# Row-pair tiles of 32x32 dealt between three parts of the scores, and the products of the largest tile made earlier

## The chip, the cores and the metric

The kernel runs on all 8 cores of one Trainium2 chip. Each core works on one batch element, one group of four image chunks and one group of rows; the cores exchange nothing. The metric is the device time of the slowest core in microseconds (us): 1750.81 us is the median of three runs of the kernel before (1740.78 to 1777.7).

## The reference

A pre-normalised channel attention over an image of 2 x 192 x 256 x 256: group normalisation, a 1x1 convolution to q, k and v, a depthwise 3x3 convolution of all three, scores between channels (per head, summed over pixels), softmax, and a projection that is added to x.

```python
x = x + _L0_conv_ref(_gn(x), qkv_w, dw_w, proj_w, temperature)
# _L0_conv_ref(x, ...):
qkv = jnp.einsum('oc,bchw->bohw', qkv_w, x)
qkv = jax.lax.conv_general_dilated(qkv, dw_w, window_strides=(1, 1), padding='SAME',
          feature_group_count=3 * c, dimension_numbers=('NCHW', 'OIHW', 'NCHW'))
q, k, v = jnp.split(qkv, 3, axis=1)
q = q.reshape(b, HEADS, c, -1)           # the same for k and v
q = _l2norm(q); k = _l2norm(k)
attn = jnp.einsum('bhcn,bhdn->bhcd', q, k) * temperature
attn = jax.nn.softmax(attn, axis=-1)
out = jnp.einsum('bhcd,bhdn->bhcn', attn, v).reshape(b, c, h, w)
out = jnp.einsum('oc,bchw->bohw', proj_w, out)
```

## The kernel before, in words

The image's 256 rows are eight chunks of 32 rows. Row r of every chunk is worked on at once: a "set" of rows holds row r of all chunks. Stage 1 goes through 32 rows (r = 0 to 31) and makes q and k, convolves them and sums the scores. Stage 2 goes through this core's 16 rows again for v, applies the attention and projects. Every engine has its own program, written out in order by hand; semaphores tie them together. Nothing reorders it.

The q and k channels lie in four tiles: **k0** (128 channels, 8 chunks, 2048 elements to a partition), **q0** and **k_rest** (1024 elements each), and **q_rest** (the last 64 channels of q, for two rows at once, hence "row pair"). Step r of stage 1, on each engine:

- **TensorE** (by_pixels): first_conv makes the 1x1 convolution of a later set into two PSUM banks (L501 with the first 128 input channels, L506 with the other 64), one group of two fills at a time; between the groups to_pixels transposes the convolved row r (L565) through two other banks; then make_scores adds 16 matmuls of row r to the scores of the 8 heads (L573). In every odd step convolve_row_pair follows: the 3x3 convolution of q_rest for the next two rows, as 144 products of 32x32 tiles with diagonal matrices (L525), into the banks that the fills and the transposes use. The profile counts two records for each of these fp32 matmuls, one for a transpose.
- **ScalarE** (take_step): takes the fills out of PSUM (take_u, L803), the transposed pixels (take_pixels, L826) and, in odd steps, the row pair (take_row_pair, L833); sums squares for the norms (square, L846); and makes the first two or three of the nine tap products of a later row (product, L876): product 0 straight into the accumulator, products 1 and 2 into product_mem.
- **GpSimd** issues the DMAs that add product_mem to the accumulator (add_products, L421). A next product waits until the one ahead of it has been added, since they share the buffer.
- **VectorE** adds the other taps (L1139): six of k0, seven of q0 and seven of k_rest for each row, 20 instructions. Tap 3 of k0 waits for the third product's addition.
- **SyncE** loads x sets into two buffers (load_set) when the fills of an older set have been made.

Even steps have 8 fills (groups 0 to 3); odd steps begin with the two fills of q_rest and have 10 (groups 0 to 4). take_step makes products of row r+3 (0 and 1) and, of row r+2, the third one of k0.

Of the kernel before, what the change touches and what calls it, by code (L numbers as in the profile page):

```python
# [26 lines left out]
HEADS, HC = 8, 24  # L27
CHUNKS = 8
ROWS1 = H // CHUNKS
# [138 lines left out]
def conv_preact_core(nc, x_img, x_k, x_v, x_own, w_qkv_t, taps_in, proj_in, temperature, ident_in, group_avg_in, group_sel_in,  # L168
# [22 lines left out]
    with ExitStack() as ctx:  # L191
# [224 lines left out]
        @block.gpsimd  # L416
        def _(pool):
            def add_product(m, r, n):

                pool.wait_ge(product_made[m], made(m, r, n))  # L420
                pool.dma_start(conv_of(m, r), product_of[m], accum_op=ALU.add).then_inc(product_added[m], DMA)  # L421

            def add_products(tiles, r):
                for n in range(1, max(PRODUCTS[m] for m in tiles)):
                    for m in tiles:
                        if n < products(m, r):
                            add_product(m, r, n)

            def add_out(r):

                pool.wait_ge(late_evac, late_index["projected", r, 3] + (5 if r == LAST_ROW else 1))
                if r == 0:
                    pool.wait_ge(input_copied, DMA * ROWS2)
                pool.dma_start(out[:, r], result[:, r % 2], accum_op=ALU.add).then_inc(out_stored[r % 2], DMA)

            for r in range(1, ROWS1):
                add_products(["q0", "k_rest", "k0"] if r >= 3 else DVE_TILES, r)
# [13 lines left out]
        def _(pe):  # L451
# [77 lines left out]

            def convolve_row_pair(r):  # L530


                if r == 0:
                    pe.wait_ge(diag_made, 1)
                pe.wait_ge(u_evac, filled["u"])
                if "small" in filled:
                    pe.wait_ge(small_evac, filled["small"])
                tap_tiles(r, False, 0, 0, start=True)
                tap_tiles(r, False, 1, 2).then_inc(pair_half, 1)
                pe.wait_ge(pair_half, r // 2 + 1)  # L540
                tap_tiles(r, True, None, 1, stop=True).then_inc(pair_ready, 1)
                pairs["u"] = pairs["small"] = r // 2 + 1

# [23 lines left out]

            def make_scores(r):
                pe.wait_ge(small_evac, max(small_index["k_rest", r, 1], small_index["q_rest", r - r % 2, 1]) + 1)
                for h in range(HEADS):  # L570
                    heads = slice(HC * h, HC * (h + 1))
                    for half in range(2):
# [4 lines left out]
                                       skip_group_check=True)  # L577
                mm.then_inc(scores_done, 1)

            def by_pixels(r, fills):  # L580
# [21 lines left out]
            for r in range(ROWS1):  # L602
# [4 lines left out]
                if r == 0:  # L607
                    convolve_row_pair(r)
                if r == 2:
# [159 lines left out]
        def _(act):  # L769
# [135 lines left out]

            def take_step(r, fills):

                groups = fill_groups(r, fills)
                ahead = r + 3 < ROWS1
                take_u(groups[0])  # L910
# [4 lines left out]
                square("k0", r, 1)  # L915
                take_u(groups[2])
                take_pixels("q0", r, (0, 1))
                if r + 2 < ROWS1:
                    end_products(DVE_TILES, r + 2)
                if r % 2 == 0:  # L920
# [3 lines left out]
                    take_u(groups[4])  # L924
                    square("q0", r)
                    square("k_rest", r)
                    if ahead:
                        product("k0", r + 3, 0)
                    square("q_rest", r)
                else:  # L930
                    take_u(groups[3])
# [4 lines left out]
                    if ahead:  # L936
                        product("k0", r + 3, 0)
                if ahead:
                    product("q0", r + 3, 0)
                    product("q0", r + 3, 1)  # L940
                if r % 2 and r + 1 < ROWS1:
                    take_row_pair(r + 1)
                if ahead:
                    product("k_rest", r + 3, 0)
                    product("k_rest", r + 3, 1)
                    product("k0", r + 3, 1)
                if r + 2 >= ROWS1:
                    begin_products(STAGE2, r + 3 - ROWS1)

            for r in range(ROWS1):  # L950
                if r:
                    take_step(r - 1, step_fills1[r])
                else:
# [41 lines left out]

            take_step(ROWS1 - 1, step_fills2[0])

# [309 lines left out]
```

## Time and profile before

| | before |
|---|---|
| median of three runs | 1750.81 us |
| the profiled execution | 1746.01 us |
| its span on the slowest core (core 2; the others 1714.3 to 1742.4) | 1744.1 us |
| TensorE matmul busy | 1364.5 us (78%) |
| VectorE busy | 1519.4 us (87%) |
| ScalarE busy | 1111.0 us (64%) |
| mean granted TensorE clock, core 2 | 0.913 |
| share of the chain that ended last: TensorE / ScalarE / DMA / issue / VectorE | 57 / 16 / 12 / 9 / 6% |

The profile is of the slowest core. PE is TensorE's matmuls and PEld its weight loads, DVE is VectorE, ACT ScalarE, POOL GpSimd. Time is in us from the span's start. "Idle before" is the time for which an engine stood still just before an instruction, with what released it; "issue" means that no semaphore shows a reason. Stage 1 lies between about 160 and 1300 us. The granted clock is a share of 2.4 GHz: 1.00, or 0.50, which is 1.2 GHz.

### The profile page before, as it was taken

Reading aid. Unit: us, or ns where it says so; the run is one execution under the profiler, and the core shown is the slowest. Engines: PE = TensorE matmul, PEld = TensorE weight load, DVE = VectorE, ACT = ScalarE, POOL = GpSimd, SP = SyncE. Lnnn points to the kernel's source line nnn. Section 1 sums busy time; section 2 is a strip of 40 time slices with the busy share of each in tenths; the row PEclk is TensorE's granted clock in tenths of the full one; section 3 lists DMA queues with packets and bytes.
Section 4 is the critical chain, followed back from the end, with each engine's and each line's share of the span. In section 5 each row is a group of like instructions: output and inputs, shape, how many; then the busy total and the mean of one; then the engine's idle time right before and its main releaser. Section 6 shows DMA issues by size and latency. Waiting matters only on the chain.

```text
span 1744.1 us, 34032 instructions; the slowest of 8 cores (1714.3 to 1744.1 us)
## 1 busy us (share of the span) xinstructions
PE 1364.5 (78%) x14488; PEld 773.4 (44%) x14488; DVE 1519.4 (87%) x1135; ACT 1111.0 (64%) x2383; POOL 148.0 (8%) x175
## 2 busy tenths in 40 slices
PE   0003988798788888888988987988788599999996
PEld 0002234445444444544544454445443365666576
DVE  5786888898898898898988988988979979999993
ACT  0000558879779869779778787797575354565641
POOL 0000000100100011001001011000000010111100
PEclk9999989899989989999988898898898688999998
DMA  9997457566576576666675575665645367888763
GB/s 306 345 346 251 133 130 189 121 160 161 137 166 136 138 177 139 152 176 145 146 182 132 141 179 123 165 136 131 164 125 120 96 166 164 178 198 190 182 117 66
DMA packets 44808, 288.15 MB, mean 165 GB/s; under 512 B 7920, under 2 KB 9072, under 8 KB 25200
## 3 DMA queue, kind: packets, MB, share of 16 engines
q0 software_dynamic: 24336, 132.66, 38.8%
q1 hardware_dynamic: 20320, 153.31, 26.8%
q8 instruction: 114, 1.87, 0.4%
q14 instruction: 38, 0.31, 0.1%
HBM read 147.00 MB, written 25.18 MB: 99 GB/s over the span
## 4 chain that ended last, share of the span: by engine, by line
PE 57%; ACT 16%; DMA 12%; issue 9%; DVE 6%; SPq 0%; ACTq 0%; POOLq 0%; POOL 0%; DVEq 0%
PE psum L501 19%; PE psum L506 10%; DMA u_mem<-x_img 6%; PE psum L525 6%; PE psum L565 5%; ACT junk L846 4%; PE psum L573 4%; ACT product_mem L876 4%; PE psum L676 3%; PE psum L659 3%; PE psum L644 3%; ACT u_mem L803 2%; DMA result<-product_mem 2%; DMA conv_mem<-product_mem 2%; DVE result L1139 2%
## 5 line engine op out<-in xcount | busy, mean ns | idle before, releaser
L1139 DVE SCALAR_TENSOR_TENSOR conv_mem<-u_mem,taps,conv_mem 128x1024 f32<-128x1024 f32 (+1 forms) x599 | 947.8, 1656 | 80.3 <-DMA conv_mem<-product_mem 74.9
L501 PE MATMUL psum<-x_ring,w_main 128*128 128x512 f32 (+1 forms) x1104 | 464.4, 670 | 139.1 <-ACT u_mem L803 118.3
L803 ACT ACTIVATE u_mem<-psum,u_bias 128x512 f32<-128x512 f32 x382 | 241.6, 687 | 142.2 <-PE psum L506 135.4
L1139 DVE SCALAR_TENSOR_TENSOR result<-u_mem,taps,result 128x1024 f32<-128x1024 f32 (+1 forms) x146 | 254.3, 1777 | 50.8 <-DMA result<-product_mem 38.7
L501 PEld LDWEIGHTS psum<-x_ring,w_main 128*128 128x128 f32 (+1 forms) x1104 | 143.4, 179 | 323.7 <-ACT u_mem L803 178.6
L506 PE MATMUL psum<-x_ring,w_rest 64*128 64x512 f32 (+1 forms) x1104 | 244.9, 656 | 0.0
L876 ACT ACTIVATE product_mem<-u_mem,taps 128x2048 f32<-128x2048 f32 (+1 forms) x153 | 238.0, 1576 | 2.3 <-DMA result<-product_mem 1.2
L421 POOL DMA_DIRECT2D conv_mem<-product_mem x107 | 92.2, 862 | 1131.1 <-ACT product_mem L876 1116.9
L573 PE MATMUL psum<-qk_mem 128*96 128x192 f32 x1024 | 175.2, 330 | 11.1 <-ACT qk_mem L826 11.1
L573 PEld LDWEIGHTS psum<-qk_mem 128*96 128x96 f32 x1024 | 164.7, 164 | 28.8 <-ACT qk_mem L826 14.6
L846 ACT ACTIVATE junk<-conv_mem 128x256 f32<-128x256 f32 x416 | 168.2, 421 | 1.4 <-ACT junk L846 0.4
L826 ACT ACTIVATE qk_mem<-psum 128x512 f32<-128x512 f32 x288 | 156.3, 602 | 11.5 <-PE psum L565 11.5
L525 PE MATMUL psum<-u_mem,diag 32*32 32x256 f32 x4608 | 120.4, 434 | 44.2 <-issue 41.5
L1048 DVE BATCH_NORM_STATS2 qk_mem<-u_mem 128x6 f32<-128x512 f32 x192 | 116.1, 678 | 35.8 <-DMA u_mem<-x_img 35.7
L506 PEld LDWEIGHTS psum<-x_ring,w_rest 64*128 64x128 f32 (+1 forms) x1104 | 60.4, 168 | 185.5 <-issue 185.5
L876 ACT ACTIVATE conv_mem<-u_mem,taps 128x1024 f32<-128x1024 f32 (+1 forms) x87 | 127.1, 1472 | 0.0
L565 PEld LDWEIGHTS psum<-ident,conv_mem 128*128 128x128 f32 x832 | 89.1, 141 | 81.0 <-issue 68.6
L454 PE MATMUL psum<-gn,conv_mem 128*128 128x2 f32 x2 | 0.6, 348 | 157.8 <-DMA edge_mask<-edge_mask_in 157.8
L565 PE MATMUL psum<-ident,conv_mem 128*128 128x128 f32 x832 | 113.5, 279 | 3.8 <-ACT qk_mem L826 3.1
L525 PEld LDWEIGHTS psum<-u_mem,diag 32*32 32x32 f32 x4608 | 71.0, 109 | 86.1 <-issue 58.5
L833 ACT ACTIVATE conv_mem<-psum 128x256 f32<-128x256 f32 x64 | 19.4, 390 | 136.6 <-PE psum L525 136.6
L889 ACT ACTIVATE gn<-gn 128x2 f32<-128x2 f32 x1 | 0.2, 203 | 158.2 <-DVE gn L1069 158.2
(122 smaller groups left out, 1266.4 us busy)
## 6 DMA issues: line engine op xcount, KB each, us to landing
conv_mem<-product_mem POOLq DMA_DIRECT2D x53, 1024.0 KB, 7.9
x_ring<-x_k SPq DMA_DIRECT2D x34, 1536.0 KB, 8.2
u_mem<-x_img SPq DMA_DIRECT2D x23, 2048.0 KB, 19.4
conv_mem<-product_mem POOLq DMA_DIRECT2D x54, 512.0 KB, 7.5
x_ring<-x_v SPq DMA_DIRECT2D x18, 1536.0 KB, 7.7
result<-product_mem POOLq DMA_DIRECT2D x20, 1024.0 KB, 8.1
out_dram<-x_own SPq DMA_DIRECT2D x16, 768.0 KB, 11.1
out_dram<-result POOLq DMA_DIRECT2D x16, 768.0 KB, 12.3
```

What stands on the lines that cost most here:

```text
L421: pool.dma_start(conv_of(m, r), product_of[m], accum_op=ALU.add).then_inc(product_added[m], DMA)
L501: pe.matmul(to, w_main[:, col:col + width], x_ring[:, x_set % 2, s:s + 3:2, :], start=True, stop=False)
L506: mm = pe.matmul(to, w_rest[rows, col:col + width], x_ring[rows, x_set % 2, slot:slot + 2, :], start=False, stop=True)
L525: mm = pe.matmul(psum[GROUP * s:GROUP * (s + 1), bank, 0:W], diag[rows, 3 * dy + dx, :], u["q_rest"][rows, (r // 2 + over) % U_RING["q_res ...
L565: mm = pe.transpose(to, conv_of(m, r)[:, s, P * half:P * (half + 1)], ident[:, :])
L573: mm = pe.matmul(psum[0:LQ, 4 + h // 2, LK * (h % 2):LK * (h % 2 + 1)], q_t[:, r % 2, half, heads, :].rearrange("p c s -> p (c s)"), k_t[: ...
L803: ins = act.activation(rows, bank, ACT.Identity, bias=u_bias[:, i:i + 1])
L826: act.activation(to, bank, ACT.Identity).then_inc(small_evac, 1)
L846: ins = act.activation(junk[:, s % 4, :], conv_of(m, r)[:, s, :], ACT.Square, accum_out=sq_part[:, slot, at:at + 1])
L876: act.activation(to, u[m][:, g % 4, :, n:n + W], ACT.Identity, scale=taps[:, i, n:n + 1]).then_inc(product_made[m], 1)
L1048: ins = dve.bn_stats(bn[:, at, :], gn_in[k % GN_RING][:, BN * j:BN * (j + 1)])
L1139: dve.scalar_tensor_tensor(acc, u[m][:, (g + dy) % 4, :, dx:dx + W], taps[:, i, k:k + 1], acc, ALU.mult, ALU.add).then_inc(taps_done[m], 1)
```

## The change

1. **Row pair.** In odd steps make_scores and convolve_row_pair alternate: three heads of the scores, the first 48 of the 144 tile products, three heads, the next 48, the last two heads, the last 48. The waits on PSUM that stood ahead of the tiles now stand behind the first three heads; the semaphore that the scores are done now follows the second third. At r = 0 the three parts follow one another as before.
2. **k0's products.** Product 1 of k0 (row r+3) is made directly behind product 0, ahead of the other tiles and of the row pair; it stood at the end of the step. Product 2 of k0 (row r+2) is made behind the first two transposes of the step; it stood behind those of q0. The DMAs of k0 move with them, and so GpSimd's queue has the order k0, q0, k_rest at every row.
3. **ScalarE's order.** The squares of k0 each move one place later. At the end of an even step the two fills of q_rest of the next, odd step are taken ahead of the squares of k_rest and q_rest and of the products of q0 and k_rest (`take_u(after)`); they were taken at the beginning of the odd step.

No computation is added or removed; SyncE's and VectorE's programs are the same.

```diff
+            def convolve_row_pair(r, part):
+                if part == 0:
+                    if r == 0:
+                        pe.wait_ge(diag_made, 1)
+                    pe.wait_ge(u_evac, filled["u"])
+                    if "small" in filled:
+                        pe.wait_ge(small_evac, filled["small"])
+                    tap_tiles(r, False, 0, 0, start=True)
+                elif part == 1:
+                    tap_tiles(r, False, 1, 2).then_inc(pair_half, 1)
+                else:
+                    pe.wait_ge(pair_half, r // 2 + 1)
+                    tap_tiles(r, True, None, 1, stop=True).then_inc(pair_ready, 1)
+                    pairs["u"] = pairs["small"] = r // 2 + 1
...
-                make_scores(r)
                 if r % 2 and r + 1 < ROWS1:
-                    convolve_row_pair(r + 1)
+                    make_scores(r, range(0, 3))
+                    convolve_row_pair(r + 1, 0)
+                    make_scores(r, range(3, 6))
+                    convolve_row_pair(r + 1, 1)
+                    make_scores(r, range(6, 8))
+                    convolve_row_pair(r + 1, 2)
+                else:
+                    make_scores(r)
...
                 take_pixels("k0", r, (0, 1))
-                square("k0", r, 0)
+                if r + 2 < ROWS1:
+                    end_products(DVE_TILES, r + 2)
                 take_u(groups[1])
...
                     take_u(groups[4])
-                    square("q0", r)
-                    square("k_rest", r)
                     if ahead:
                         product("k0", r + 3, 0)
+                        product("k0", r + 3, 1)
+                    square("q0", r)
+                    take_u(after)
+                    square("k_rest", r)
                     square("q_rest", r)
+                    if ahead:
+                        begin_products(("q0", "k_rest"), r + 3)
```

TensorE at the end of an odd step of stage 1, before (L573 scores, L525 tiles of the row pair, L501 and L506 the first fills of the next step):

```order
L573 MATMUL psum<-qk_mem 96x192 x16
L525 MATMUL psum<-u_mem,diag 32x256 x144
L501 MATMUL psum<-x_ring,w_main 128x512 x2
L506 MATMUL psum<-x_ring,w_rest 128x512 x2
L565 MATMUL psum<-ident,conv_mem 128x128 x8
```

and in the changed kernel (L577 is the scores, L568 the transposes):

```order
L577 MATMUL psum<-qk_mem 96x192 x6
L525 MATMUL psum<-u_mem,diag 32x256 x48
L577 MATMUL psum<-qk_mem 96x192 x6
L525 MATMUL psum<-u_mem,diag 32x256 x48
L577 MATMUL psum<-qk_mem 96x192 x4
L525 MATMUL psum<-u_mem,diag 32x256 x48
L501 MATMUL psum<-x_ring,w_main 128x512 x2
L506 MATMUL psum<-x_ring,w_rest 128x512 x2
```

The same 16 and 144 matmuls stand in six runs instead of two.

ScalarE from the last fills of an even step into the odd step that follows, before (L803 takes fills, L846 squares, L876 products, L826 pixels):

```order
L803 ACTIVATE u_mem<-psum,u_bias 128x2x256 x2
L846 ACTIVATE junk,sq_part<-result 128x256 x4
L846 ACTIVATE junk,sq_part<-logits_mem 128x256 x4
L876 ACTIVATE result<-u_mem,taps 128x2048
L846 ACTIVATE junk,sq_part<-conv_mem 128x256 x4
L876 ACTIVATE result<-u_mem,taps 128x1024
L876 ACTIVATE product_mem<-u_mem,taps 128x1024
L876 ACTIVATE logits_mem<-u_mem,taps 128x1024
L876 ACTIVATE product_mem<-u_mem,taps 128x1024
L876 ACTIVATE product_mem<-u_mem,taps 128x2048
L803 ACTIVATE u_mem<-psum,u_bias 128x2x256 x2
L826 ACTIVATE qk_mem<-psum 128x128x4 x2
```

and in the changed kernel (L815, L858, L888 and L838 in the same roles):

```order
L815 ACTIVATE u_mem<-psum,u_bias 128x2x256 x2
L888 ACTIVATE result<-u_mem,taps 128x2048
L888 ACTIVATE product_mem<-u_mem,taps 128x2048
L858 ACTIVATE junk,sq_part<-result 128x256 x4
L815 ACTIVATE u_mem<-psum,u_bias 128x2x256 x2
L858 ACTIVATE junk,sq_part<-logits_mem 128x256 x4
L858 ACTIVATE junk,sq_part<-conv_mem 128x256 x4
L888 ACTIVATE result<-u_mem,taps 128x1024
L888 ACTIVATE product_mem<-u_mem,taps 128x1024
L888 ACTIVATE logits_mem<-u_mem,taps 128x1024
L888 ACTIVATE product_mem<-u_mem,taps 128x1024
L838 ACTIVATE qk_mem<-psum 128x128x4 x2
```

The second taking of fills, the one of the next step, stands behind the squares of q0 instead of behind all products, and both large products (128x2048) have moved to the front.

## Rows read from the trace of the kernel before

**Rows 1.** The chain of waits (start us, us, what): scores ahead of row pairs.
```profile
294.13 5.37 PE psum L573 x32
...
1243.71 5.37 PE psum L573 x32
```
**Rows 2.** Waits from 368 to 1249 us: total us, times, longest us.
```profile
DVE conv_mem L1139 <- DMA conv_mem<-product_mem: 64.7, 17, 8.0
...
ACT conv_mem L833 <- PE psum L525: 111.9, 13, 9.6
...
PE psum L525 <- issue: 32.3, 14, 2.9
```
**Rows 3.** Timeline: VectorE and GpSimd at the end of one row's taps (start us, us).
```profile
703.80 30.41 DVE L1139 SCALAR_TENSOR_TENSOR conv_mem<-u_mem,taps,conv_mem 128x2048 f32<-128x2048 f32 x20
...
734.50 0.86 POOL L421 DMA_DIRECT2D conv_mem<-product_mem  x1 [11.95 <-ACT product_mem L876]
...
742.17 28.02 DVE L1139 SCALAR_TENSOR_TENSOR conv_mem<-u_mem,taps,conv_mem 128x2048 f32<-128x2048 f32 x18 [7.96 <-DMA conv_mem<-product_mem]
```
**Rows 4.** Timeline of TensorE around one row pair, up to the next odd step.
```profile
699.97 5.44 PE L573 MATMUL psum<-qk_mem 128*96 128x192 f32 x32
705.34 2.81 PE L525 MATMUL psum<-u_mem,diag 32*32 32x256 f32 x134
709.20 3.42 PE L525 MATMUL psum<-u_mem,diag 32*32 32x256 f32 x128 [1.06 <-issue]
714.85 1.15 PE L525 MATMUL psum<-u_mem,diag 32*32 32x256 f32 x26 [2.23 <-issue]
717.03 3.75 PE L501 MATMUL psum<-x_ring,w_main 128*128 128x512 f32 x4 [1.03 <-ACT conv_mem L833]
...
723.11 1.98 PE L501 MATMUL psum<-x_ring,w_main 128*128 128x512 f32 x4
...
745.30 1.09 PE L565 MATMUL psum<-ident,conv_mem 128*128 128x128 f32 x8
...
751.70 3.78 PE L501 MATMUL psum<-x_ring,w_main 128*128 128x512 f32 x4 [5.30 <-ACT u_mem L803]
```
**Rows 5.** Timeline of TensorE at other row pairs: fills behind the tiles, and one run of tiles.
```profile
311.45 3.78 PE L501 MATMUL psum<-x_ring,w_main 128*128 128x512 f32 x4
...
377.75 1.96 PE L501 MATMUL psum<-x_ring,w_main 128*128 128x512 f32 x4 [0.92 <-ACT conv_mem L833]
...
773.61 5.51 PE L525 MATMUL psum<-u_mem,diag 32*32 32x256 f32 x249
...
1261.40 3.39 PE L501 MATMUL psum<-x_ring,w_main 128*128 128x512 f32 x4 [0.92 <-ACT conv_mem L833]
```
**Rows 6.** Stretches of 1 us: PE, PEld, DVE, ACT, POOL busy; clock; DMA share; GB/s.
```profile
711.00:712.00 1.00, 1.00 (x67) 0.68 (x36) 1.00 (x2) 0.00 (x0) 0.00 (x0) 1.00 1.07 213
...
715.00:716.00 1.00, 1.00 (x26) 0.12 (x22) 1.00 (x2) 0.00 (x0) 0.00 (x0) 0.50 0.00 0
```
**Rows 7.** Timeline of ScalarE from a row pair into the following odd step.
```profile
705.83 1.15 ACT L876 ACTIVATE product_mem<-u_mem,taps 128x1024 f32<-128x1024 f32 x1
...
716.22 1.21 ACT L833 ACTIVATE conv_mem<-psum 128x256 f32<-128x256 f32 x4 [9.24 <-PE psum L525]
...
722.36 1.26 ACT L803 ACTIVATE u_mem<-psum,u_bias 128x512 f32<-128x512 f32 x2 [0.97 <-PE psum L506]
...
732.19 2.02 ACT L876 ACTIVATE product_mem<-u_mem,taps 128x2048 f32<-128x2048 f32 x1
...
736.88 1.27 ACT L803 ACTIVATE u_mem<-psum,u_bias 128x512 f32<-128x512 f32 x2
...
739.82 0.42 ACT L846 ACTIVATE junk<-logits_mem 128x256 f32<-128x256 f32 x1
...
750.98 1.24 ACT L803 ACTIVATE u_mem<-psum,u_bias 128x512 f32<-128x512 f32 x2
...
756.78 1.26 ACT L803 ACTIVATE u_mem<-psum,u_bias 128x512 f32<-128x512 f32 x2 [2.01 <-PE psum L506]
```

More of the change, by code:

```diff
@@ L436, in _ @@
             for r in range(1, ROWS1):
-                add_products(["q0", "k_rest", "k0"] if r >= 3 else DVE_TILES, r)
+                add_products(DVE_TILES, r)
             add_products(STAGE2, 1)
@@ L528, in tap_tiles @@
                 return mm
[L530 to L542, printed above, removed]
+            def convolve_row_pair(r, part):
[12 more added lines that the diff above has]
+                    pairs["u"] = pairs["small"] = r // 2 + 1
             def convolved(m, r):
@@ L566, in to_pixels, with make_scores @@
                     mm.then_inc(small_ready, 1)
-            def make_scores(r):
-                pe.wait_ge(small_evac, max(small_index["k_rest", r, 1], small_index["q_rest", r - r % 2, 1]) + 1)
-                for h in range(HEADS):
+            def make_scores(r, heads_of=range(HEADS)):
+                if 0 in heads_of:
+                    pe.wait_ge(small_evac, max(small_index["k_rest", r, 1], small_index["q_rest", r - r % 2, 1]) + 1)
+                for h in heads_of:
                     heads = slice(HC * h, HC * (h + 1))
@@ L577, in make_scores @@
                                        skip_group_check=True)
-                mm.then_inc(scores_done, 1)
+                if HEADS - 1 in heads_of:
+                    mm.then_inc(scores_done, 1)
             def by_pixels(r, fills):
@@ L607, in _ @@
                 if r == 0:
-                    convolve_row_pair(r)
+                    for part in range(3):
+                        convolve_row_pair(r, part)
                 if r == 2:
@@ L904, in _, with take_step @@
             take_u(first_fills1[n + 6:])
-            def take_step(r, fills):
+            def take_step(r, fills, after):
                 groups = fill_groups(r, fills)
                 ahead = r + 3 < ROWS1
-                take_u(groups[0])
+                if r == 0 or r % 2 == 0:
+                    take_u(groups[0])
                 take_pixels("k0", r, (0, 1))
-                square("k0", r, 0)
+                if r + 2 < ROWS1:
+                    end_products(DVE_TILES, r + 2)
                 take_u(groups[1])
                 take_pixels("k0", r, (2, 3))
-                square("k0", r, 1)
+                square("k0", r, 0)
                 take_u(groups[2])
                 take_pixels("q0", r, (0, 1))
-                if r + 2 < ROWS1:
-                    end_products(DVE_TILES, r + 2)
+                square("k0", r, 1)
                 if r % 2 == 0:
@@ L937, in take_step @@
                         product("k0", r + 3, 0)
[L938 to L946, printed above, removed]
+                        product("k0", r + 3, 1)
+                        product("q0", r + 3, 0)
+                        product("q0", r + 3, 1)
+                    if r + 1 < ROWS1:
+                        take_row_pair(r + 1)
+                    if ahead:
+                        product("k_rest", r + 3, 0)
+                        product("k_rest", r + 3, 1)
                 if r + 2 >= ROWS1:
@@ L994, in exps @@
                 ins.then_inc(exps_ready, 1)
-            take_step(ROWS1 - 1, step_fills2[0])
+            take_step(ROWS1 - 1, step_fills2[0], [])
             act.wait_ge(sums_ready, 1)
```

2 lines of the change are left out of this document (1 added, 1 removed).

## The prediction

> **What bounds the kernel now.** I read the chain of waits first. Stage 1 repeats itself once for every two rows: the scores ahead of a row pair begin at 294.13 us and, fourteen pairs later, at 1243.71 [rows 1], so a pair of steps takes 67.8 us. There are fifteen such pairs, because a row pair stands at the end of the odd steps 1 to 29. The change touches nothing outside stage 1 and what feeds it.
>
> VectorE looks like the bound, with 87% busy in the table of the profile. The stage says otherwise. It does the 20 instructions of a row in 30.41 us and then stands for 7.96 us until k0's last addition lands [rows 3]; two rows without a wait would be 60.8 us, seven less than the period. VectorE has 6% of the chain, TensorE and ScalarE 73%. So the loop goes through these two, and VectorE's wait is what is left over. That is the first choice in this text, and a rival below turns on it.
>
> In the loop I look for idle time of both. ScalarE's largest wait is for the row pair: 111.9 us in 13 pairs, 8.6 us each [rows 2]. TensorE has then made 16 score matmuls in 5.4 us, and its 288 tile records take from 705.34 to 716.00 [rows 4]. Undisturbed they run at 22.1 ns each: 249 of them in 5.51 us [rows 5], which would be 6.4 us for 288. The rest are pauses with no semaphore behind them (32.3 us in 14 pauses, 2.3 us each [rows 2]), and a lower clock after them: 1.00 at 711 us, 0.50 at 715 us [rows 6], and then 44 ns a record for the last 26 [rows 4]. The clock, now 1.2 instead of 2.4 GHz, is still low in the fills that follow: 3.75 us for four records that take 1.98 us in the next group [rows 4]. So it is in twelve of the fifteen pairs, from 311.45 to 1261.40; three are like the 1.96 us at 377.75 [rows 5].
>
> What the pauses are decides the case. Two of them in one row pair stand exactly 128 records apart [rows 4]. A record is a weight load and a matmul, so that is 256 instructions. The reading that I choose: instructions arrive in blocks of 256, and a block that is worked off faster than the next arrives ends in a pause. From the rows a block takes 128 x 22.1 ns + 2.3 = 5.1 us to arrive. The Trainium skill, "Runtime: NRT & Kernel Launch", section "Instruction fetch mechanics", has the same block (16 KiB, 256 instructions) but calls its crossing mostly hidden; the trace agrees with the size and, for these short tiles, not with the hiding. By the page's sentence alone the pauses would be something else and the first term below would be nothing.
>
> **The change, part by part.** T is the time at which ScalarE begins to take the row pair, S the start of the scores.
>
> *(a) Dealing out, pauses.* Before: ScalarE has finished its last product at 706.98 [rows 7], 7.0 us after S at 699.97 [rows 4], and waits 8.6 us: T = S + 15.6. Now a block of 128 records holds 12 or 8 score records of 170 ns (5.44 us / 32 [rows 4]) among tiles: 12 and 116 take 4.6 us, a pause of 0.5; 8 and 120 take 4.0, a pause of 1.1. By where blocks can begin, the first falls into a pair with a chance of 0.6 and the second with 0.57, together 0.9 us. Scores 5.4, tiles 6.4, pauses 0.9, handing over 0.2 (716.00 to 716.22): T = S + 12.9, **2.7 us less**. Bounds: no pause at all, 3.6; pauses as long as before, 1.3. ScalarE has work until S + 9.0 now, with k0's product 1 (2.0 us) ahead of the row pair, so it still waits for TensorE and the whole gain counts.
>
> *(b) The clock after it.* Without a stop of two microseconds there is nothing like what preceded the fall at 715 us, and I take the clock as full. From the take-over at 716.22 ScalarE got the next fills at 722.36 [rows 7]: 0.8 us to the start of L501, 3.75 for it, 1.6 for L506. At the full clock that is 0.8 + 1.98 + about 1.1 = 3.9 instead of 6.1. ScalarE is ready by then, with 1.2 + 2.1 us of work left behind the row pair; it had 2.0 more, k0's product 1, which the three fast pairs felt (5.2 us). So 2.2 us in twelve pairs and 1.3 in three, **2.0 us**. Bounds: 0 if the clock still falls, 2.2.
>
> *(c) k0's products.* The third product stood at 732.19 [rows 7], its addition was issued at 734.50 and VectorE went on at 742.17, 7.7 us later [rows 3]. Made behind the first pixels it comes that much earlier. I cost this at nothing gained: VectorE is not in the loop, so its wait moves. In its place four squares (1.8 us) come later where a product of 2.0 us comes earlier, **0.3 us more** in the even step with its waits for transposes (bounds 0 and 0.6). The product now needs the addition of k0's product 1 landed; that is issued at about S + 7 and is wanted at T + 6, 12 us later, against 7.7. GpSimd issues k0 first, as ScalarE makes it first; q0 and k_rest wait in that queue for nothing new, as k0 is made ahead of them in both steps.
>
> *(d) The early taking.* Before, TensorE stood 5.30 us at the end of an even step [rows 4] while ScalarE worked from 736.88 to 750.98 without idling [rows 7], and then ScalarE waited 2.01 us at 756.78 for fills made at the low clock [rows 7]. Now ScalarE reaches `take_u(after)` at 736.88 + 2.9 + two products of 2.0 = 743.8, but TensorE has its fills ready only at about 745.2, ahead of the transposes at 745.30 [rows 4]: a new wait of 1.4 us. Behind it are the squares and the products of q0 and k_rest, and VectorE, which has them a row ahead. TensorE gets one group of fills further (3 us) and then stands again, for the transposes' banks, until ScalarE takes pixels; its clock falls as before. ScalarE's work there is the same, so I leave about 0.9 us of the old wait: **0.3 us more**. Bounds: 0.5 less, if the old wait goes and half the new, and 1.5 more, if both stay.
>
> *(e) Six runs instead of two.* Scores to tiles costs TensorE nothing visible: 705.41 to 705.34 [rows 4]. From tiles to anything else the only price is the 0.22 us of handing over. The four added turns cost 0 to 0.2 us each; I take 0.1, as one direction shows none: **0.4 us more**. The Trainium skill, "TensorEngine Tiling (Array Packing)", section "Key Properties", says that changing the tiling mode drains TensorE, which speaks against this change; it gives no price, and without the drain the sum would be 0.4 us a pair better.
>
> Sum for a pair: -2.7 - 2.0 + 0.3 + 0.3 + 0.4 = -3.7 us, a period of 64.1, still above VectorE's 60.8. Fifteen pairs: -55.5 us. Against the profiled execution of 1746.0 us (span 1744.1 and 1.9 around it; 4.8 below the median of 1750.8): **1690 us**.
>
> **The rivals.**
>
> *Pauses and clock stay.* If the pauses aren't the arrival of blocks but something that these tiles meet each time, the row pair has them in any cut, a pair gains 1.3 us at most in (a), the clock may fall as before, and (c) to (e) cost 1.0: 0.3 us a pair, 1741 us; with the clock full 2.3 us, 1711 us. For it: no row names the cause, and the first of the two pauses was 1.06, so the time of a block varies. Against it: the distance of 128. It is also the case in which the change doesn't do what it says.
>
> *VectorE's wait was the loop after all.* If the early third product lets everything run at VectorE's pace, the period is 60.8: 15 x 7.0 = 105 us, 1641 us. For it: VectorE's 8 us wait is of the size of the excess. Against it: ScalarE and TensorE would have to lose 7 us, more than (a) and (b) hold together.
>
> *Slower: the clock falls inside the dealt stretch.* Then the scores, full-size work that now runs at 2.4 GHz, run at half: 5.4 us more; tiles at 44 ns instead of 22 cost 6.3 more, while the pauses go. T = S + 5.4 x 2 + 12.7 + 0.2 = 23.7, 8.1 us more than before; (b) gains nothing and (c) to (e) cost 1.0: 9.1 x 15 = 137 us, 1883 us. It decides from the point where it happens in 3.7 / (3.7 + 9.1) = 29% of the pairs. Against it: 249 tiles in a row ran at the full pace for 5.5 us [rows 5].
>
> **How the numbers follow.** Forecast 0.58, pauses and clock stay 0.27, VectorE's pace 0.09, slower 0.06. The forecast's own range, with no pauses, free turns and the good end of (c) and (d) (5.8 us a pair) to pauses as long as before, is 1659 to 1711 us. The range of 8 in 10 adds most of the first rival and leaves out VectorE's pace and the slow case: 1655 to 1736. Faster by over 2%, about what a measurement of this kernel can tell from no change, means under 1715.8 us: 0.58 + 0.09 = 0.67. The first rival is within 2%: 0.27. Slower: 0.06.
>
> **What would show it.** In the profile of the changed kernel: (a) idle "issue" ahead of L525 near 0.9 us a pair instead of 2.5, and ScalarE's wait for the row pair near 4 us instead of 8.6; (b) the first fills behind the tiles at 1.98 us; (c) VectorE still waiting about 3 us a pair; (d) a wait of 1 to 1.5 us at the early taking; the scores of odd steps 64 us apart. A period at 61 with VectorE busy throughout would be the second rival; a granted clock of 0.50 at the second part of the scores the third. I am wrong if pauses stand behind 128 records whatever is dealt between them.

## The result and the profile after

The changed kernel takes 1741.45 us (median of 20 runs, 1726.49 to 1747.18); the kernel before, in 20 runs, 1748.33. The ratio is 0.996, 95% interval 0.9943 to 0.9977: some 7 us less, where the forecast was 56 us and the range ended at 1736. Some executions run longer at a lower granted clock on some cores: the ratios here leave them out and the medians don't, and of one profile below, the changed kernel with the late load, whose cores 2 and 3 had 0.89 against 0.93, core 1 is read instead of the slowest.

| | before | after |
|---|---|---|
| the profiled execution, its span | 1746.0, 1744.1 us | 1742.05, 1740.1 us (core 2) |
| TensorE, VectorE, ScalarE busy | 1364.5, 1519.4, 1111.0 us | 1343.8, 1519.7, 1111.1 us |
| first, last scores of odd steps | 294.13, 1243.71 us | 298.33, 1248.45 us |
| from the last of these to the end | 500.4 us | 491.7 us |

The chain of waits after (start us, us, what) has the scores of the first and of the fifteenth pair, which answer to [rows 1]:

```profile
298.33 2.12 PE psum L577 x12
...
1248.45 2.12 PE psum L577 x12
```

Fourteen periods are 950.1 us, 67.9 each, as before: on the slowest core stage 1 has gained nothing at all. Core 2 is the slowest in both profiles, and of the changed kernel's cores it has the longest period; the mean over the eight cores falls from 67.43 to 66.87 us, and their last scores of an odd step begin 5 us earlier. What core 2 gained stands behind these scores, for the most part where nothing was changed: in the three stretches of 50 us from 1344 us the granted clock was 0.66, 0.81 and 0.89 before, and in those from 1348 us it is 0.73, 1.00 and 1.00. The waits from 368 to 1249 us (total us, times, longest us) say what moved, two of the kernel before and then the changed kernel:

```profile
PE psum L501 <- ACT u_mem L803: 69.0, 19, 5.6
...
ACT u_mem L803 <- PE psum L506: 32.9, 22, 2.7
```

```profile
PE psum L568 <- ACT qk_mem L838: 76.8, 26, 5.7
ACT u_mem L815 <- PE psum L506: 69.4, 38, 4.7
ACT conv_mem L845 <- PE psum L525: 69.1, 13, 10.0
...
DVE conv_mem L1155 <- DMA conv_mem<-product_mem: 61.0, 20, 8.7
...
DVE result L1155 <- DMA result<-product_mem: 23.1, 9, 7.5
...
PE psum L525 <- issue: 18.4, 10, 3.3
...
PE psum L501 <- issue: 3.5, 1, 3.5
```

ScalarE waits 69.1 us for the row pair instead of 111.9, and the pauses inside the tiles are 18.4 us instead of 32.3 [rows 2]. But ScalarE's waits for fills have grown from 32.9 to 69.4 us, nearly by what was saved, and TensorE stands as long as before, now at the transposes (L568) instead of at the fills (L501).

I cut each period into four parts at instructions of the timelines: S, the first scores of the odd step; T, ScalarE's first instruction on the row pair; G, its next taking of fills; E, the first scores of the even step. Means over the fourteen whole pairs, us, for every kernel of this study (each on its slowest core, but for the one named above):

| kernel | S to T | T to G | G to E | E to next S | period |
|---|---|---|---|---|---|
| before | 15.49 | 6.10 | 14.70 | 31.54 | 67.83 |
| after | 14.36 | 4.94 | 14.89 | 33.67 | 67.87 |
| no early taking | 13.97 | 4.95 | 14.89 | 31.70 | 65.51 |
| dealing only | 13.73 | 5.36 | 15.05 | 32.02 | 66.16 |
| no dealing | 14.80 | 5.22 | 15.20 | 34.07 | 69.30 |
| k0's product behind | 13.39 | 5.30 | 23.14 | 34.01 | 75.84 |
| late load, no early taking | 12.07 | 4.28 | 14.88 | 31.58 | 62.82 |
| before with the late load | 13.13 | 5.39 | 16.19 | 33.17 | 67.88 |
| after with the late load | 12.07 | 4.19 | 14.89 | 33.96 | 65.10 |
| late load, no early taking, no dealing | 12.85 | 4.89 | 15.23 | 32.07 | 65.05 |
| late load, no early taking, clock kept | 12.39 | 4.54 | 14.89 | 30.74 | 62.57 |

So the change saves 1.1 us from S to T, 1.2 from T to G, and gives 0.2 back from G to E and 2.1 from E to the next S. As means over the eight cores it saves 1.9 and 1.2, and gives back 0.2 and 2.3.

Two things in the timelines asked for experiments. **The early taking**: ScalarE (start us, us, what, idle before) at the second fills of an odd step and at the end of the even step that follows,

```profile
704.51 1.27 ACT L815 ACTIVATE u_mem<-psum,u_bias 128x512 f32<-128x512 f32 x2 [1.77 <-PE psum L506]
...
758.83 1.27 ACT L815 ACTIVATE u_mem<-psum,u_bias 128x512 f32<-128x512 f32 x2 [1.95 <-PE psum L506]
```

and TensorE ahead of the first of them, in the same columns:

```profile
696.71 1.97 PE L568 MATMUL psum<-ident,conv_mem 128*128 128x128 f32 x8 [5.55 <-ACT qk_mem L838]
699.66 3.75 PE L501 MATMUL psum<-x_ring,w_main 128*128 128x512 f32 x4 [0.98 <-ACT u_mem L815]
```

ScalarE waits twice in a pair of steps now: 1.95 us at `take_u(after)`, whose fills stand behind the even step's scores (758.83), and 1.77 us at the odd step's next fills (704.51), as 2.01 before [rows 7]; the means of fourteen pairs are 1.97 for the first, and 2.17 against 2.07 for the second. Behind `take_u(after)` TensorE does the fills of q_rest and one more group, then stands 5.55 us for the transposes' banks and makes the next fills at half speed (3.75 us for four records, as in [rows 4]).

**Pauses that come and go**: one row pair with them and one without, TensorE,

```profile
712.13 2.19 PE L577 MATMUL psum<-qk_mem 128*96 128x192 f32 x12
714.26 2.13 PE L525 MATMUL psum<-u_mem,diag 32*32 32x256 f32 x96
716.31 2.19 PE L577 MATMUL psum<-qk_mem 128*96 128x192 f32 x12
718.43 1.34 PE L525 MATMUL psum<-u_mem,diag 32*32 32x256 f32 x46
721.09 1.38 PE L525 MATMUL psum<-u_mem,diag 32*32 32x256 f32 x50 [1.32 <-issue]
722.41 1.54 PE L577 MATMUL psum<-qk_mem 128*96 128x192 f32 x8
723.88 1.91 PE L525 MATMUL psum<-u_mem,diag 32*32 32x256 f32 x70
728.66 1.15 PE L525 MATMUL psum<-u_mem,diag 32*32 32x256 f32 x26 [2.87 <-issue]
730.84 3.51 PE L501 MATMUL psum<-x_ring,w_main 128*128 128x512 f32 x4 [1.03 <-ACT conv_mem L845]
...
932.74 2.13 PE L525 MATMUL psum<-u_mem,diag 32*32 32x256 f32 x96
935.79 1.95 PE L501 MATMUL psum<-x_ring,w_main 128*128 128x512 f32 x4 [0.93 <-ACT conv_mem L845]
```

Between the two pauses stand 50 + 8 + 70 = 128 records, scores and tiles together: the boundary is one of instructions, whatever they are. But the block that took 4.7 us to work off (721.09 to 725.79) was followed by a pause of 2.9, so the next took 7.6 us to come, not 5.1; and four pairs (858 to 1118 us) have no pause at all, 12.07 us from S to T, the fills at full speed (1.95 us) and a period of 64.84, nearly the 64.1 of the forecast, the early taking's loss included. Where the blocks begin has a part in it. The first pause of a pair stands 13 records earlier from one pair to the next (at records 218, 205, 192, 179, 166 and 153 behind S, and at 216, 203 and 190 in the last three), and the pairs between, the ninth to the twelfth, have no pause on any of the eight cores, nor in the runs below without the early taking and, but for 0.2 us on one core, with k0's product behind. What runs beside the tiles has the other part. The same transfers are issued at the two row pairs, but land later at the one with pauses (transfer, KB, us from issue to landing), 711 to 732 and then 921 to 942 us:

```profile
x_ring<-x_k SPq DMA_DIRECT2D x1, 1536.0 KB, 8.7
conv_mem<-product_mem POOLq DMA_DIRECT2D x1, 1024.0 KB, 9.2
out_dram<-x_own SPq DMA_DIRECT2D x1, 768.0 KB, 10.2
...
x_ring<-x_k SPq DMA_DIRECT2D x1, 1536.0 KB, 6.1
conv_mem<-product_mem POOLq DMA_DIRECT2D x1, 1024.0 KB, 7.4
...
out_dram<-x_own SPq DMA_DIRECT2D x1, 768.0 KB, 7.6
```

SyncE issues the load of x and the copy behind it 0.2 and 0.5 us after S, because the odd step's fills are then made. And the page counts the instruction blocks as a DMA queue of their own (packets, MB, share):

```profile
q8 instruction: 114, 1.87, 0.4%
```

TensorE's 14488 matmuls and 14488 weight loads are 113.2 blocks of 256, so these 114 packets of 16 KB are TensorE's program (with the 14944 matmuls of the last run below, 116.75 blocks, there are 117). In the pair at 712 they move 6.4 and 14.1 us after S (found in stretches of 0.25 us), 2.2 to 2.6 us ahead of the end of each pause. So it is in the kernel before: the 131 pauses of over 0.3 us in the tiles of its eight cores end 2.2 to 2.8 us after such a packet. The packets share the DMA engines with 2.25 MB that start at S.

### The profile page after: what moved, and what is told of

The parts are those of the page before. It is cut to its first block, busy times and chain, and to the rows that moved or that the text cites. A ratio compares the mean times of both kernels' runs of the same rounds, so it can differ in the third digit from the quotient of the medians.

```text
span 1740.1 us, 34032 instructions; the slowest of 8 cores (1708.9 to 1740.1 us)
## 1 busy us (share of the span) xinstructions
PE 1343.8 (77%) x14488; PEld 762.2 (44%) x14488; DVE 1519.7 (87%) x1135; ACT 1111.1 (64%) x2383; POOL 148.0 (9%) x175
## 3 DMA queue, kind: packets, MB, share of 16 engines
q1 hardware_dynamic: 20320, 153.31, 26.2%
## 4 chain that ended last, share of the span: by engine, by line
PE 59%; ACT 14%; DVE 10%; DMA 9%; issue 7%; SPq 1%; ACTq 0%; POOLq 0%; POOL 0%; DVEq 0%
PE psum L501 20%; PE psum L506 10%; PE psum L577 9%; PE psum L525 6%; DMA u_mem<-x_img 6%; PE psum L568 5%; DVE conv_mem L1155 5%; ACT product_mem L888 4%; DVE qk_mem L1064 2%; ACT junk L858 2%; ACT qk_mem L838 2%; PE psum L656 2%; PE psum L671 2%; ACT u_mem L815 2%; PE psum L688 2%
## 5 line engine op out<-in xcount | busy, mean ns | idle before, releaser
L1155 DVE SCALAR_TENSOR_TENSOR conv_mem<-u_mem,taps,conv_mem 128x1024 f32<-128x1024 f32 (+1 forms) x599 | 947.7, 1655 | 80.9 <-DMA conv_mem<-product_mem 75.5
L501 PE MATMUL psum<-x_ring,w_main 128*128 128x512 f32 (+1 forms) x1104 | 447.7, 652 | 75.7 <-ACT u_mem L815 52.2
L815 ACT ACTIVATE u_mem<-psum,u_bias 128x512 f32<-128x512 f32 x382 | 242.2, 690 | 182.4 <-PE psum L506 179.0
L501 PEld LDWEIGHTS psum<-x_ring,w_main 128*128 128x128 f32 (+1 forms) x1104 | 138.7, 174 | 254.6 <-issue 126.0
L888 ACT ACTIVATE product_mem<-u_mem,taps 128x2048 f32<-128x2048 f32 (+1 forms) x153 | 240.9, 1575 | 0.0
L506 PE MATMUL psum<-x_ring,w_rest 64*128 64x512 f32 (+1 forms) x1104 | 240.6, 646 | 0.0
L577 PE MATMUL psum<-qk_mem 128*96 128x192 f32 x1024 | 181.6, 331 | 13.3 <-ACT qk_mem L838 11.1
L577 PEld LDWEIGHTS psum<-qk_mem 128*96 128x96 f32 x1024 | 161.3, 163 | 43.4 <-issue 28.7
L568 PE MATMUL psum<-ident,conv_mem 128*128 128x128 f32 x832 | 123.2, 295 | 66.6 <-ACT qk_mem L838 66.6
L858 ACT ACTIVATE junk<-conv_mem 128x256 f32<-128x256 f32 x416 | 168.3, 423 | 1.5
L838 ACT ACTIVATE qk_mem<-psum 128x512 f32<-128x512 f32 x288 | 156.3, 601 | 14.6 <-PE psum L568 14.6
L568 PEld LDWEIGHTS psum<-ident,conv_mem 128*128 128x128 f32 x832 | 97.0, 150 | 146.2 <-ACT qk_mem L838 71.9
L506 PEld LDWEIGHTS psum<-x_ring,w_rest 64*128 64x128 f32 (+1 forms) x1104 | 58.7, 164 | 176.9 <-issue 176.9
L525 PE MATMUL psum<-u_mem,diag 32*32 32x256 f32 x4608 | 111.7, 395 | 29.4 <-issue 27.8
L888 ACT ACTIVATE conv_mem<-u_mem,taps 128x1024 f32<-128x1024 f32 (+1 forms) x87 | 128.4, 1475 | 0.0
L525 PEld LDWEIGHTS psum<-u_mem,diag 32*32 32x32 f32 x4608 | 64.4, 104 | 64.7 <-issue 47.6
L1155 DVE SCALAR_TENSOR_TENSOR logits_mem<-u_mem,taps,logits_mem 128x1024 f32<-128x1024 f32 x70 | 89.5, 1279 | 2.0 <-DMA logits_mem<-product_mem 2.0
```

The lines of the kernel that those rows point to most:

```text
L501: pe.matmul(to, w_main[:, col:col + width], x_ring[:, x_set % 2, s:s + 3:2, :], start=True, stop=False)
L506: mm = pe.matmul(to, w_rest[rows, col:col + width], x_ring[rows, x_set % 2, slot:slot + 2, :], start=False, stop=True)
L525: mm = pe.matmul(psum[GROUP * s:GROUP * (s + 1), bank, 0:W], diag[rows, 3 * dy + dx, :], u["q_rest"][rows, (r // 2 + over) % U_RING["q_res ...
L568: mm = pe.transpose(to, conv_of(m, r)[:, s, P * half:P * (half + 1)], ident[:, :])
L577: mm = pe.matmul(psum[0:LQ, 4 + h // 2, LK * (h % 2):LK * (h % 2 + 1)], q_t[:, r % 2, half, heads, :].rearrange("p c s -> p (c s)"), k_t[: ...
L815: ins = act.activation(rows, bank, ACT.Identity, bias=u_bias[:, i:i + 1])
```

## The experiments

**No early taking.** The changed kernel, `take_u(after)` left out; the fills are taken at the beginning of the odd step.

```diff
-                if r == 0 or r % 2 == 0:
-                    take_u(groups[0])
+                take_u(groups[0])
...
-                    take_u(after)
```

> The changed kernel, but the fills of q_rest are taken at the beginning of the odd step again (no take_u(after)); all else as changed. Theory A, the early taking costs: the time from the even step's scores to the next odd step's scores, 33.7 us in the changed kernel and 31.5 before, returns to about 31.5, and the whole kernel gains 2.1 us in 15 pairs, 32 us: about 1710 us, 0.978 of the kernel before. Rival, the 2.1 us come from k0's products standing earlier in both steps: the stretch stays at 33.5 and the time at about 1741 us.

Measured: 1719.85 us, 0.978 (0.970 to 0.986). E to next S is 31.70 us, as before the change. ScalarE's wait for fills, from 368 to 1249 us:

```profile
ACT u_mem L815 <- PE psum L506: 43.2, 26, 5.7
```

That is 26.2 us less in 13 pairs, 2.0 a pair: the wait at the early taking is what was added to the loop. TensorE stands as long as ever (68.4 us in 14 waits for u_mem). The early taking costs 0.018, some 32 us.

**Dealing only.** The kernel before with part 1 of the change alone; k0's products and ScalarE's order as before.

```diff
-                make_scores(r)
                 if r % 2 and r + 1 < ROWS1:
-                    convolve_row_pair(r + 1)
+                    make_scores(r, range(0, 3))
+                    convolve_row_pair(r + 1, 0)
+                    make_scores(r, range(3, 6))
...
```

> The kernel before, with the dealing out of the row pair alone; ScalarE's and GpSimd's orders as before. Theory A with the pauses lengthened by k0's earlier addition: without that addition in the row pair's stretch, scores to row pair takes 13.3 us (14.4 in the changed kernel, 15.5 before), row pair to the next fills 5.1, and the rest is as before: a period of 64.6 us, 48 us less, about 1700 us. Rival, dealing out by itself shortens the pauses no more than in the changed kernel: 14.4 and 5.6, a period of 66.2, 24 us less, about 1724 us.

Measured: 1723.51 us, 0.981 (0.973 to 0.989). S to T is 1.8 us shorter and T to G 0.7; the time is that of the rival, and S to T lies between the two. Beside the run without the early taking this also prices k0's products: the two agree within their intervals.

**No dealing.** The changed kernel with its new ScalarE order, TensorE as before.

```diff
+                make_scores(r)
                 if r % 2 and r + 1 < ROWS1:
-                    make_scores(r, range(0, 3))
-                    convolve_row_pair(r + 1, 0)
...
+                    convolve_row_pair(r + 1)
```

> The changed kernel without the dealing out: scores and then the 144 tiles in one run, with the new orders of ScalarE and GpSimd. Theory A and P: scores to row pair 15.5 to 17 us, to the fills 4 to 6, the even step's scores to the next 33.6: a period of 69.5 to 71 us, 25 to 48 us slower than the kernel before, 1773 to 1796 us. Rival, the new orders by themselves neither gain nor lose: about 1748 us.

Measured: 1785.46 us, 1.016 (1.008 to 1.024). Dealing is worth 0.020 in the changed kernel and 0.019 in the kernel before: about 34 us, where 2.7 + 2.0 - 0.4 = 4.3 us a pair, 64 us, was forecast. The early taking takes nearly all of it back (0.018): that is the result.

**k0's product 1 behind the row pair.** The changed kernel; in odd steps product 1 stands at the end of the step again, its addition last in GpSimd's queue; product 2 stays early.

```diff
                         product("k0", r + 3, 0)
-                        product("k0", r + 3, 1)
                         product("q0", r + 3, 0)
...
                         product("k_rest", r + 3, 1)
+                        product("k0", r + 3, 1)
```

> The changed kernel, but in odd steps k0's product 1 is made behind the row pair and behind k_rest again, and its addition issued last, as before. Theory P, its addition delays the instruction blocks: scores to row pair falls from 14.4 to about 13.3 us and the pauses of 3 us go, while row pair to the next fills rises from 4.9 to 5.2: about 0.8 us a pair gained, 12 us, 1729 us. Rival, the pauses have nothing to do with that addition: 14.4 stays, the fills come 0.5 to 1 us later, and the kernel is 8 to 15 us slower than the changed one, about 1752 us.

Measured: 1870.39 us, 1.065 (1.051 to 1.078). S to T fell to 13.4 (a 1 MB addition is gone from that stretch), but as a mean over the eight cores only from 13.45 to 13.22; G to E grew by 8 us. ScalarE's waits in it, from 368 to 1249 us:

```profile
ACT product_mem L888 <- DMA conv_mem<-product_mem: 48.5, 8, 6.2
ACT product_mem L888 <- DMA result<-product_mem: 25.4, 4, 7.2
```

Product 2 shares its buffer with product 1 and waits until that has been added. I had looked only at S to T. Making product 2 early is bound to making product 1 early.

**The load behind the row pair.** The run without the early taking, and one wait more on SyncE: the load of the odd step, and the copy behind it, are issued when the row pair has been made.

```diff
+                if g % 2 and 7 <= g < ROWS1 + 4:
+                    sp.wait_ge(pair_ready, (g - 5) // 2 + 1)
```

> The changed kernel without the early taking (as e1_no_early), and SyncE issues the x load that falls due at the end of an odd step, with the copy of the input behind it, only when the row pair is done. Theory X, the blocks of instructions queue behind that load: with it out of the way the pauses vanish in all pairs, scores to row pair takes 12.1 to 12.5 us (14.0 in e1_no_early), the next fills come 3.9 us later (4.95), a period of 62.7 us; 42 us less than e1_no_early, about 1678 us, 0.955 of the kernel before. Rival, the pauses come from k0's addition or from the blocks' own time: 13.5 to 14 us stays and the time is that of e1_no_early, 1715 to 1720 us.

Measured: 1679.5 us, 0.9605 (0.954 to 0.967). S to T is 12.07 us in all fifteen pairs (and in 119 of 120 of the eight cores), and no "issue" ahead of the tiles is left in the waits. That the load beside them makes the pauses is shown, as far as load and copy go together; the two were not parted.

**The same wait on the kernel before.** The two lines above, nothing else.

> The kernel before with that later x load alone: no dealing out, no new orders. Theory X: also in one run of 144 tiles most of the pauses go, scores to row pair falls from 15.5 to about 12.8 us and the next fills come at 5.1 instead of 6.1: a period of 64.2 us, 54 us less, about 1695 us. Rival, a run of tiles outpaces the blocks whatever else is moved, 5.1 us for a block against 2.8 of work: 15.5 stays, no change, about 1748 us.

Measured: 1743.39 us, 0.993 (0.989 to 0.998). S to T falls by 2.4 us, but G to E and E to S grow by 3.1. ScalarE's waits from 368 to 1249 us, and TensorE in one even step (start us, us):

```profile
ACT product_mem L878 <- DMA conv_mem<-product_mem: 25.2, 15, 4.6
ACT product_mem L878 <- DMA result<-product_mem: 11.0, 6, 3.3
```

```profile
817.43 1.87 PE L567 MATMUL psum<-ident,conv_mem 128*128 128x128 f32 x8 [1.82 <-ACT qk_mem L828]
819.99 7.57 PE L575 MATMUL psum<-qk_mem 128*96 128x192 f32 x32 [0.69 <-ACT qk_mem L828]
```

Here k0's product 1 is made at the end of the step, its addition now runs beside the late load, and ScalarE's product 2 waits for it; TensorE then stands, and the scores take 7.57 us instead of 5.44. The run above has neither row. It has dealing too, but the run below without dealing has the late load and k0's early products alone and takes 0.969: k0's early products, worth nothing by themselves, are what lets the load go late. I had not seen that.

**The same wait on the changed kernel**, the early taking kept.

> The changed kernel with one thing changed: in odd steps SyncE issues the next load of x (1.5 MB) and the copy behind it only when the row pair is made, and no longer at the start of the scores. The early taking of fills stays. Theory X (the load's packets hold up the instruction blocks of TensorE): every pair of steps becomes like those which had no pause in the changed kernel: 12.1 us from the start of the scores to the take-over of the row pair, 3.9 to the next fills, a period of 64.8 instead of 67.9 us, so 15 x 3.1 = 46 us less, 1695 us, 0.970 of the kernel before. Theory P (pauses belong to the tiles and the gain of the earlier experiment came from leaving out the early taking alone): 14.4 us and about 1741 us stay, 0.996.

Measured: 1741.06 us (median of six, 1714 to 1784); 0.976 (0.972 to 0.981), which compares 1714 to 1718 us with 1753 to 1762. On core 1 every pair has 12.07 from S to T, and after the first a period of 64.8 us, as expected; the last scores of an odd step begin at 1206.48 instead of 1248.45, 42 us earlier (23 earlier than on core 1 of the changed kernel); the total keeps 34. The pair that answers to the one at 712 us above, TensorE and then SyncE (start us, us):

```profile
693.67 2.13 PE L527 MATMUL psum<-u_mem,diag 32*32 32x256 f32 x96
695.73 1.54 PE L579 MATMUL psum<-qk_mem 128*96 128x192 f32 x8
697.20 2.12 PE L527 MATMUL psum<-u_mem,diag 32*32 32x256 f32 x96
700.25 1.95 PE L503 MATMUL psum<-x_ring,w_main 128*128 128x512 f32 x4 [0.92 <-ACT conv_mem L847]
```

```profile
699.40 0.33 SPq L332 DMA_DIRECT2D x_ring<-x_k  x1
```

TensorE's program is the same to the instruction in both, so are its blocks; their packets move at 3.1 and 8.4 us after S instead of 6.4 and 14.1, and nothing pauses. On core 1 of the changed kernel they move at 5.8 and 12.3. The time at which load and copy are issued is all that was changed, and it sets when the blocks come.

**No dealing, with the late load and without the early taking.**

> The changed kernel without dealing (16 score matmuls, then all 144 tile products), without the early taking, and with the x load of odd steps issued behind the row pair: k0's products and the late load alone. If a block of instructions without a load beside it still takes longer than the 2.8 us in which 128 tile records are done, pauses stay in the undealt run: about 13.1 us from the scores to the take-over (as in the kernel before with the late load alone) instead of 12.07, a period of 63.9 and 1695 us, 0.968; dealing is then worth 16 us. If the load was the whole cause, the run has no pauses: 12.1 us, 1680 us, 0.960, as with dealing, and dealing is worth nothing once the load is away.

Measured: 1728.9 us (median of five, 1700 to 1835); 0.969 (0.963 to 0.975), against 0.9605 with dealing. TensorE's pauses in the tiles from 368 to 1249 us:

```profile
PE psum L527 <- issue: 7.7, 10, 2.7
```

0.8 us each, one of them 2.7, S to T 12.85. So without the load a block comes in about 2.8 + 0.8 = 3.6 us on average: too late for 128 tile records in a row (2.8 us), early enough in the two runs above for a dealt block (4.0 to 4.6). With the load away dealing is worth 0.008; the intervals overlap, but over the eight cores the period is 64.19 us here and 62.86 with dealing. A row pair without pauses (core 3, TensorE and then ScalarE taking it) gives the price of the turns:

```profile
822.88 5.44 PE L575 MATMUL psum<-qk_mem 128*96 128x192 f32 x32
828.25 6.20 PE L527 MATMUL psum<-u_mem,diag 32*32 32x256 f32 x288
...
834.57 1.21 ACT L835 ACTIVATE conv_mem<-psum 128x256 f32<-128x256 f32 x4 [2.78 <-PE psum L527]
```

S to T is 11.69 us here, the shortest of any undealt pair in these profiles; no dealt one is under 12.07.

**The clock kept.** The kernel with the late load and without the early taking, and 14 matmuls of 128 columns more in every odd step (and four at the first scores), behind k0's first transposes, where TensorE stands 5.5 us. They write columns of the scores' banks that nothing reads.

```diff
                 to_pixels("k0", r, (0, 1))
+                if r % 2:
+                    for n in range(14):
+                        keep_clock(n)
```

> e5_late_load with 14 matmuls of 128 columns, whose results nobody reads, in the odd step where TensorE stands about 5 us for ScalarE (behind the first two transposes), some 3.5 us of work. Theory: the wait of 1.2 to 2 us that follows comes from the clock at 1.2 GHz in those fills; with TensorE busy the clock stays at 2.4 GHz, even scores to odd scores falls from 31.7 to about 30.3 us, a period of 61.3: about 20 us less than e5_late_load, 1657 us. Rival, the clock falls all the same or ScalarE's own work sets that stretch: no gain against e5_late_load, or a few us lost where the added products run into the fills.

Measured: 1675.93 us (median of four, 1657 to 1708); 0.947 (0.939 to 0.955), the fastest kernel here (1656.1 us span). TensorE at the added matmuls (start us, us):

```profile
707.41 3.22 PE L574 MATMUL psum<-ident 128*96 128x128 f32 x28
713.11 3.61 PE L503 MATMUL psum<-x_ring,w_main 128*128 128x512 f32 x4 [2.48 <-ACT u_mem L827]
```

E to next S falls by 0.8 us, in spite of a first group that is still slow here. The slowest core, read here, has begun the last scores only 5 us earlier (1170.2 instead of 1174.9), because pauses are back in three of its fifteen pairs, in spite of the late load:

```profile
PE psum L527 <- issue: 2.6, 3, 1.5
```

They stand 305 to 315 records behind S; the added matmuls have moved the blocks. Why these come too late is open. Six of the other cores have no pause, and as a mean over the eight E to next S falls from 31.67 to 30.66 us, 1.0 where 1.4 was expected, and the period from 62.86 to 61.86; the last scores begin 16 us earlier and the spans are 22 us shorter. So most of the gain is in stage 1, and the clock goes with it: from E to next S the mean granted clock of the eight cores is 0.96, and 0.90 without the added matmuls. It is kept in part only: on core 5 the fills behind them take 1.98 us in four of fourteen pairs and 3.1 to 3.7 in the others. Of the rest a part lies near the end, where the two kernels do the same work: on the slowest cores the run without the added matmuls had a granted clock of 0.50 in the 25 us from 1649.9, and this one 1.00 in those from 1620.2.

## Why the prediction was wrong, step by step

**(a) Pauses.** Forecast 2.7 us less, 2.3 with (e); measured 1.1 on the slowest core and 1.9 as the mean of the eight (dealing alone 1.8 and 1.7). The mechanism, blocks of 256 instructions that come too late, was right; the size of its one number was not. I took 5.1 us as what a block takes, from [rows 4], and it is what a block took beside a 1.5 MB load that had started with the scores: about 3.6 on average without it, up to 7.6 with it. The 1 MB addition of k0's product 1 (9.2 us), which the change itself moved into that stretch, has a small part: 0.2 us a pair over the eight cores when it is moved out again. The spread among the fifteen pairs of before was a sign of it: 1.06 and 2.23 us in one pair [rows 4], and 249 records in a row in another [rows 5]. The text held it for a point of the first rival, and did not ask which transfers ran beside. Nor are the places of the pauses a matter of chance, as it took them: the program sets where its blocks begin.

**(b) The clock.** Forecast 2.0 less, measured 1.2. Right where a pair has no long pause (T to G 3.93, as forecast 3.9), and 5.5 to 6.7 in the three pairs from 640 to 784 us with the longest (the fills at 730.84 take 3.51). In the fifth it is 8.0: the second block ends at the fills themselves, and the pause stands there, the 3.5 us of L501 in the waits above. The first pair has 8.1, as it had 8.5 before. It failed with (a), not by itself.

**(c) k0's products.** Forecast 0.3 more, measured 0.2 (14.70 to 14.89); VectorE still waits (61.0 and 23.1 us), as said. Right; but their use, to take k0's addition out of the way of a later load, was not seen.

**(d) The early taking.** This step failed outright: 0.3 us more was forecast, with a bound of 1.5 if both waits stay, and E to next S grew by 2.1, of which leaving it out gives 2.0 back. Both waits stayed. The new one was forecast as 1.4 us and is 1.95: in the pair read above the fills are taken 28.8 us after T, about where I had them (29.0), but ScalarE is there at 26.9 instead of 27.6, as it had been helped by (b). Of the old one I credited 1.1 us, and nothing of it went (2.07 to 2.17 us, means of fourteen pairs): it comes from the slow first fills, and TensorE stands before them as long as ever. 1.97 + 0.10 is the 2.1 that was lost; over the eight cores it is 2.3. The bound was the new wait alone at its forecast size, with nothing for an error in either arrival.

**(e) Six runs.** Forecast 0.4 more, and right: without pauses a dealt pair takes 12.07 us and an undealt one 11.69. The Trainium skill, "TensorEngine Tiling (Array Packing)", section "Key Properties", says that a change of tiling mode drains TensorE; the rows agree as far as a price of some 0.1 us for each added turn goes.

Together, on the slowest core: (d) missed 1.8 us a pair, (a) and (b) 2.0, (c) gained 0.1; the period is 67.9 instead of 64.1. One sum of the prediction is off: with no pauses, free turns and the good ends of (c) and (d) it is 3.6 + 2.0 + 0.5 = 6.1 us a pair and not 5.8, so the low end of that range is 1655 and not 1659; nothing hangs on it.

The first rival, pauses that these tiles meet in any cut, ends at the time that was measured (1711 to 1741 us), by a wrong reason: four of fifteen pairs have none, and one wait on SyncE removes them all in this kernel. Nor is VectorE the loop in the changed kernel. The slow rival did not occur: in the pairs read here a dealt stretch ran at half speed only behind a pause. The rule of "Runtime: NRT & Kernel Launch", section "Instruction fetch mechanics", in the Trainium skill, that crossing a block is mostly hidden, holds here for the dealt tiles of the two kernels in which no load runs beside them, and fails when one does, for tiles in one run (0.8 us on average) and in three pairs of the last kernel.

## What to carry to other kernels

A pause of an engine with no semaphore behind it can be its own program arriving late; look at the packets of the instruction queue, and at which large transfers were issued just ahead, before giving it a fixed price. Where short instructions come fast, issue large loads behind them: two lines on SyncE were worth as much here (0.018 to 0.020) as the whole dealing, but on the kernel before, where an addition was in their way, 0.007. Moving a taking ahead on an engine that is in the loop pays only if what it takes is already made; price both the new wait and the old one, and count the old one as gone only if what makes it late goes too. The slowest core is the metric, but one core's rows can hide what an edit does: read the others beside it.

## What was not expected of the hardware

Instruction blocks are held up by the data that the DMA engines move: the same two packets of 16 KB moved 3.1 and 8.4 us after the start of the scores without a load, 6.4 and 14.1 with one. The block begun at 721.09 was worked off at 725.79, and the next came into use at 728.66, some 2.3 us after its packet had moved.
